# Loading all residual rows of a graph block during the stage before the one that adds to them

## The diff under test

All ten groups of residual rows get a buffer of their own, a tensor of 125 x 50 x 256 floats that lives through both stages. The loads are issued from the same queue as the weight pieces of the second product, one group of 640 KB (two transfers) behind every second piece. In the residual stage the queue issues no loads; VectorE waits for each group's own semaphore and adds in place, and the stores read from the large buffer.

```diff
+ROWS_GROUP = 5
...
+            k.R = sb("residual_in", [TR, NT, C], F32, big)
+            k.r_in = [k.sem(f"residual_rows_in{n}") for n in range(NT // ROWS_GROUP)]
             with ExitStack() as st:
                 gnn_mlp_stage(k, st)
...
             for n in range(NRAW):
                 load(n)
+            def rows(n):
+                at = n * ROWS_GROUP
+                move_rows(sp, k.R[:, at:at + ROWS_GROUP, :],
+                          k.r_d[at * TR:(at + ROWS_GROUP) * TR, :].rearrange("(g p) c -> p g c", g=ROWS_GROUP), k.r_in[n])
+
             for n in range(HERE):
                 store(n)
                 if n + NRAW < HERE:
                     load(n + NRAW)
+                if n % 2:
+                    rows(n // 2)
...
-    R = [sb(f"residual_in{m}", [TR, G, C], F32, st) for m in range(DEEP)]
+    R = [k.R[:, n * G:(n + 1) * G, :] for n in range(NG)]
...
         def _(sp):
-            for n in range(NG):
-                m = n % DEEP
-                if n >= DEEP:
-                    sp.wait_ge(x1_out[m], MOVED * (n // DEEP))
-                    sp.wait_ge(xn_done, n - DEEP + 1)
-                move_rows(sp, R[m][:, :, :], k.r_d[rows(n), :].rearrange("(g p) c -> p g c", g=G), r_in[m])
+            sp.wait_ge(x1_out, MOVED * NG)
...
-                move_rows(pool, k.acc_d[rows(n), :].rearrange("(g p) c -> p g c", g=G), R[n % DEEP][:, :, :], x1_out[n % DEEP])
+                move_rows(pool, k.acc_d[rows(n), :].rearrange("(g p) c -> p g c", g=G), R[n], x1_out)
...
-                r, m = R[n % DEEP], n % OUT
-                dve.wait_ge(r_in[n % DEEP], MOVED * (n // DEEP + 1))
+                r, m = R[n], n % OUT
+                dve.wait_ge(k.r_in[n], MOVED)
```

More of the change, by code:

```diff
@@ L1445, in residual_stage @@
     nc, sb, sem = k.nc, k.sb, k.sem
-    G = 5
+    G = ROWS_GROUP
     NG = NT // G
     two = range(2)
-    DEEP, OUT = 4, 3
+    OUT = 3
     Z = [sb(f"activatedT{h}", [128, G, CB, TR], F32, st) for h in two]
-    R = [sb(f"residual_in{m}", [TR, G, C], F32, st) for m in range(DEEP)]
+    R = [k.R[:, n * G:(n + 1) * G, :] for n in range(NG)]
     XN = [sb(f"tokens{m}", [TR, G, C], F32, st) for m in range(OUT)]
@@ L1456, in residual_stage @@
     std = sb("ln2_std", [TR, G], F32, st)
-    r_in = [sem(f"residual_rows_in{m}") for m in range(DEEP)]
-    x1_out, tok_out = [sem(f"x1_out{m}") for m in range(DEEP)], [sem(f"token_rows_out{m}") for m in range(OUT)]
+    x1_out, tok_out = sem("x1_out"), [sem(f"token_rows_out{m}") for m in range(OUT)]
     z_done, zt_full, x1_done, std_in, std_out, xn_done = (sem(n) for n in (
@@ L1481, in _ @@
                 pool.wait_ge(x1_done, n + 1)
-                move_rows(pool, k.acc_d[rows(n), :].rearrange("(g p) c -> p g c", g=G), R[n % DEEP][:, :, :], x1_out[n % DEEP])
+                move_rows(pool, k.acc_d[rows(n), :].rearrange("(g p) c -> p g c", g=G), R[n], x1_out)
                 pool.wait_ge(xn_done, n + 1)
                 move_rows(pool, k.tok_d[rows(n), 0:C].rearrange("(g p) c -> p g c", g=G), XN[n % OUT][:, :, :], tok_out[n % OUT])
-            for m in range(DEEP):
-                pool.wait_ge(x1_out[m], MOVED * len(range(m, NG, DEEP)))
             for m in range(OUT):
```

## The computation

```python
xn = layernorm(x)
# graph network: batch norm, relu, second product, then norm over the graph and relu
h = relu(batchnorm((xn + agg) @ W1 + b1)) @ W2 + b2
out = relu(graph_norm(graph_layernorm(h)))
x = x + xn + out + mix(xn)                 # residual rows: x + xn + mix(xn)
x = x + moe_ffn(layernorm(x))              # 8 experts, top 2
```

## Where the time went without the edit

| | |
|---|---|
| median of 3 runs | 2102.78 us (2098.34 to 2103.66) |
| profiled execution, its own time | 2105.91 us |
| its span in the profile | 2104.2 us |
| mean granted TensorE clock | 0.896 |
| busy: TensorE, GpSimd, VectorE, ScalarE | 1721.3, 1220.5, 1188.4, 798.4 us |
| second product and its weight pieces | about 1164 to 1262 us of the span |
| residual stage, first load to last logits | 1271.4 to 1354.6 us of the span |

### Its profile

One profiled execution on the slowest core, in us unless ns is written; L12 is line 12 of the kernel. 1 busy time (PEld: TensorE's weight loads), 2 busy tenths in 40 slices (PEclk: granted clock), 3 DMA queues, 4 the chain that ended last, 5 costly groups with the idle time before them and its releaser, 6 DMA issues. The chain is left out here.

```text
span 2104.2 us, 32909 instructions
## 1 busy us (share of the span) xinstructions
PE 1721.3 (82%) x9918; PEld 1373.4 (65%) x9919; DVE 1188.4 (56%) x2702; ACT 798.4 (38%) x1588; POOL 1220.5 (58%) x1145
## 2 busy tenths in 40 slices
PE   4467777777768998999998796615999999999996
PEld 3355555555555666766665676614888888888885
DVE  7455555555554666666665576697545454444443
ACT  5133333333323433433333674320444444444443
POOL 1777777777777777777774002492344444545443
PEclk8688888888879999999999996657999999999998
DMA  8666666666667676776673577680132222223232
GB/s 290 208 212 226 218 217 209 217 219 217 220 205 231 225 231 200 249 230 225 223 230 122 190 250 215 227 266 13 35 50 43 48 43 47 46 45 48 43 50 32
DMA packets 136432, 342.59 MB, mean 163 GB/s; under 512 B 31306, under 2 KB 77545, under 8 KB 122395
## 3 DMA queue, kind: packets, MB, share of 16 engines
q0 software_dynamic: 66240, 156.59, 27.9%
q1 hardware_dynamic: 63852, 184.93, 25.7%
q10 hardware_dynamic: 6255, 0.10, 0.2%
HBM read 290.54 MB, written 51.00 MB: 162 GB/s over the span
## 5 line engine op out<-in xcount | busy, mean ns | idle before, releaser
L215 POOL DMA_INDIRECT gathered<-xn_rows,src_table x832 | 826.9, 994 | 261.2 <-issue 252.7
L943 PE MATMUL bank<-edge_attr,dst_select 128*128 128x256 f32 x1664 | 477.8, 452 | 188.4 <-DVE node_sum L739 139.1
L943 PEld LDWEIGHTS bank<-edge_attr,dst_select 128*128 128x128 f32 x1664 | 374.2, 230 | 290.8 <-ACT edge_attr L838 140.8
L727 DVE TENSOR_TENSOR edge_attr<-gathered,edge_attr 128x512 f32<-128x512 f32 x416 | 261.2, 690 | 428.4 <-DMA gathered<-xn_rows,src_table 424.4
L838 ACT ACTIVATE edge_attr<-edge_attr 128x2048 f32<-128x2048 f32 x104 | 198.7, 1910 | 680.7 <-DVE edge_attr L727 680.7
L1947 PE MATMUL bank<-rowsT_parts,expert_weights 128*128 128x256 f16 x3498 | 401.2, 273 | 10.0 <-issue 6.2
L1947 PEld LDWEIGHTS bank<-rowsT_parts,expert_weights 128*128 x3498 | 339.8, 98 | 58.1 <-issue 18.0
L1908 POOL DMA_INDIRECT out<-expert_out,output_row_of_slot x106 | 180.3, 1701 | 295.9 <-ACTq L2006 250.1
L2053 DVE SCALAR_TENSOR_TENSOR gated<-bank,silu 128x512 f32<-128x512 f32 x212 | 118.5, 559 | 180.0 <-ACT silu L1992 168.7
L1960 PE MATMUL bank<-expert_weights,gated_parts 128*128 x1802 | 205.4, 273 | 0.3 <-DVE gated_parts L2061 0.3
L1960 PEld LDWEIGHTS bank<-expert_weights,gated_parts 128*128 128x128 f16 x1802 | 176.2, 98 | 21.0 <-issue 0.5
(11 more groups left out here) (298 smaller groups left out, 2103.7 us busy)
## 6 DMA issues: line engine op xcount, KB each, us to landing
edge_attr<-in_edge_attr SPq DMA_DIRECT2D x104, 1024.0 KB, 5.4
gathered<-xn_rows,src_table POOLq DMA_INDIRECT x832
raw_weights<-in_L_ffn_w SPq DMA_DIRECT2D x20, 544.0 KB, 4.7
expert_weight_parts<-weight_parts SPq DMA_DIRECT2D x20, 544.0 KB, 3.1
expert_weights<-expert_weight_parts SPq DMA_DIRECT2D x5, 2176.0 KB, 10.7
late_raw_weights<-in_L_ffn_w SPq DMA_DIRECT2D x12, 544.0 KB, 5.9
rows_in<-xn_rows SPq DMA_DIRECT2D x16, 384.0 KB
rows_in<-in_x SPq DMA_DIRECT2D x16, 384.0 KB
```

The costliest lines, as they stand in the source:

```text
L215: pool.indirect_dma_start(out=rows[:, e, :], out_offset=None, in_=k.xn_d[:, :], in_offset=bass.IndirectOffsetOnAxis(ap=k.src[:, b, e:e + 1 ...
L727: last = dve.tensor_tensor(ea[:, e:e + ADDED, :], ga[:, e:e + ADDED, :], ea[:, e:e + ADDED, :], ALU.add)
L943: last = pe.matmul(WINP[j % 2][:, 0:C], SEL[j % 3][:, e, :], EA[j % 3][:, e, :], start=e == 0, stop=e == EK - 1)
```

## Forecast, written ahead of the run

It took the residual stage as paced by VectorE, ScalarE and TensorE, and the second product as keeping TensorE busy. The sum 2102.8 - 1.1 + 3 = 2104.7 us led to a forecast of 2104.5 us, range 2098 to 2112.

## On the chip

The edit hardly moved the run time (+0.39%).

| | before | after |
|---|---|---|
| median (20 runs each) | 2102.84 us (2098.34 to 2107.31) | 2111.39 us (2104.06 to 2118.51) |
| ratio to before | 1 | 1.0039, 95% interval 1.0029 to 1.005 |
| profiled execution, its span | 2104.2 us | 2109.5 us |
| second product, first to last matmul started | 1168.5 to 1260.7 = 92.2 us | 1168.0 to 1269.2 = 101.2 us |
| last matmul started to first residual add | 16.1 us | 15.1 us |

What follows compares the result with a forecast made beforehand.

Steps and rivals of the forecast that it cites:

- the change can gain about 1.1 us there: Residual stage start: VectorE's one wait, listed as 5.64 us, gives only about 1.1 us beyond TensorE's transposes.
- delay TensorE through ScalarE: Second product: row loads ahead of weight pieces lengthen ScalarE's waits, about 2 us of each can show, before reaching TensorE.
- 22 us of transfer: Second product: ten groups of 640 KB, 6.4 MB at 294 GB/s, add 22 us of DMA work.
- Idle DMA time and the two activation buffers: Second product: idle DMA shares of 0.28 and 0.14 and buffer slack absorb part, leaving TensorE about 3 us of delay.
- No change within 0.3%: Whole kernel: the likeliest outcome, at 2104.5 us, given a chance of 0.69.
- the strongest way to the other side: Second product: DMA engines saturate, most of 22 us comes through, 10 us on TensorE, about 2112 us; slower had chance 0.23.
- The rows sit just ahead of the next piece's load in one queue: Second product: row transfers share the weight pieces' queue, just ahead of the next load; about 2 us of each can show.

## Looking back

### Why the prediction held in the gain and missed the cost

The main cause of the slowdown is that the row loads share the 16 DMA engines with the weight pieces of the second product, and that ScalarE, which must take each piece before it makes TensorE's next operand (the activated columns), has with three buffers hardly any spare time for one that lands late. Median landing of a piece went from 4.7 to 7.3 us, ScalarE's wait for pieces from 11.9 to 21.5 us, TensorE's wait for ScalarE from 13.6 to 21.2 us, and the second product became 9.0 us longer, from 92.2 to 101.2 us. With the same buffer and the loads issued behind the last piece instead, the stage took 91.4 us and the kernel 2101.6 us against 2102.6 us before.

- *In the residual stage all loads but the first are hidden, so the change can gain about 1.1 us there, not the 5.6 us that the wait is listed with.* This held. The stretch from the second product's last matmul to the first add went from 16.1 to 15.1 us, and from there to the end of the stage the time went from 77.6 to 77.3 us. All but 1.1 us of the listed wait was covered by TensorE's transposes, which the add waits for as well.
- *The moved loads land among the weight pieces, and delay TensorE through ScalarE.* This held in its mechanism, and the traces show each link. The size of the moved work, reckoned as 22 us of transfer, held too: the time that the packets of SyncE's queue took of all 16 DMA engines rose from 68.7% of 98 us (1164 to 1262 us, before) to 84.4% of 106 us (1164 to 1270 us, after), 22 us more.
- *Idle DMA time and the two activation buffers take up most of it, so TensorE loses about 3 us.* This step failed: the term measured 9.0 us. It reckoned with average idle time (the engines were at 0.72 and 0.86 in two windows) and with a chain that had so far let only 3.4 of 11.9 us of waits through. Idle time did not keep the pieces from coming late: with only five of the ten groups interleaved, at DMA shares of 0.84 and 0.92 in the windows from 1190 and from 1210 us, ScalarE's wait already grew by 0.98 us a group, as with ten (0.96 us). A piece was asked for only when VectorE had freed its buffer, 2.3 to 6.7 us before ScalarE was ready for it, and those pieces landed in 4.3 to 5.6 us even without the rows. Nor did the slack of the activation buffers take up most of it: of the 9.6 us by which ScalarE's wait grew with ten groups, 7.6 us reached TensorE. With five groups it was 2.8 of 4.9 us, so the first groups may have been cheaper for TensorE; the time of that kernel, 2107.8 us, does not bear this out, and its trace has 3.4 us at the lower clock level (0.50, 1.2 GHz), where TensorE had just stood idle for 2.20 us. With a fourth buffer for the pieces and the loads where the change put them, the stage fell from 101.2 to 92.5 us and the kernel was level with the one before (ratio 1.0005, 0.9994 to 1.0017). Half of that is not the row loads' doing: the fourth buffer also shortens the stage by 4.4 us with the loads behind the pieces.
- *No change within 0.3% is the likeliest, at 2104.5 us, and the strongest way to the other side is that the engines fill and some 10 us reach TensorE, 2112 us.* The time came out at 2111.4 us, 0.39% slower: not the likeliest outcome, but the one given a chance of 0.23. It lies inside the range only because the range reached as far as that other way. The sum with the measured terms is 2102.8 - 1.0 - 0.3 + 9.0 = 2110.5 us. The other way had the right size for TensorE's delay but not quite the reason: it spoke of most of the 22 us coming through, and 9.0 us is less than half. Full engines are only part of it: the pieces came late also at 0.84 and 0.92. With four buffers, interleaved loads still cost 5.5 us of the stage against loads behind the pieces (2104.8 against 2100.3 us for the kernel), at a DMA share of 1.06.
- *The rows sit just ahead of the next piece's load in one queue.* That is so, but it was not what mattered. With the row loads issued at the same points from GpSimd's queue the pieces landed at 7.4 us, TensorE waited 25.1 us and the kernel took 2112.1 us. The Trainium skill says this too: in "DMA: Bandwidth & Descriptors", section "Issuing engines are not separate DMA queues", transfers started by any engine run on the same 16 DMA engines and interleave, and another issuing engine saves only issue time. The trace agrees, with 7.4 us beside 7.3 us.

How the remaining cost with four buffers divides between full engines and pieces still in want of lead was not taken further: five buffers, or smaller row transfers, were not tried.

### What to carry to other kernels

Before a prefetch is moved into an earlier stage, look not only at that stage's mean DMA share but at whether its own transfers are already waited for. Here ten short waits for a piece, 11.9 us in all, were the sign that the pieces had little lead, and each added group of 640 KB made ScalarE wait about 1 us more. Put the prefetch where nothing waits on a transfer, here behind the last weight piece, under a chain of small steps during which the DMA engines were idle in the kernel before (share 0.00 from 1262 to 1270 us). And a wait whose releaser is a DMA is worth only the distance to the next-latest thing that the same instruction needs: the wait listed with 5.6 us was worth 1.0 us.

### What the runs showed of the hardware

- The DMA share of the profile goes over 1.0. Near and above it the engines still moved somewhat more, and the transfers took longer: over 1190 to 1250 us the share was 0.79, 0.94 and 1.04 (the kernel before, the changed one, the changed one with four buffers for the pieces) at 266, 299 and 325 GB/s, and the median landing of a 544 KB piece in the same kernels was 4.7, 7.3 and 9.0 us.
- One more buffer for the weight pieces was worth more than the change had to gain: with the row loads behind the pieces it took ScalarE's wait for pieces from 12.0 us to none and the second product from 91.4 to 87.0 us, with it all of the 3.7 us that TensorE had waited there beyond the 10.2 us at its start. That kernel took 2100.3 us against 2104.8 us before (ratio 0.9979, 0.9964 to 0.9995).
